# Splitting the v and feed-forward value operands of a transformer layer into high and low parts

### Which function is being tuned?

```python
h = layernorm(x)
q, k = rmsnorm(h @ wq.T + bq), rmsnorm(h @ wk.T + bk)     # per head
v = h @ wv.T + bv
x = x + softmax(mask(q k^T / 4)) v @ wo.T + bo            # causal, 64 back
h = layernorm(x); prev = shift(h, 1 token)
r  = sigmoid((mu_r * h + (1 - mu_r) * prev) @ W_r)
ka = square(relu((mu_k * h + (1 - mu_k) * prev) @ W_k))
x = x + r * (ka @ W_v)
```

### What was edited?

v and the feed-forward value product take high and low float32r parts of both operands, three instructions per 128 rows of contraction. The low part of xT is formed by VectorE from the bank that holds the transposes, and no longer by Pool from a float32 copy; ScalarE no longer makes that copy. ScalarE's square of the relu gives the high part of kact; Pool squares the relu again and subtracts the high part. The parts of kact use the buffers of the parts of xk. The constant weights are split at the start, two more of them. The core of the diff:

```diff
+        kact_hi, kact_lo = xk_hi, xk_lo
+            def square_kact(g, m):
+                pool.wait_ge(kact_hi_ready, g.after(KT, m + 1))
+                nc.gpsimd.tensor_tensor(kact[:, m, :], kact[:, m, :], kact[:, m, :], ALU.mult).then_inc(kact_ready, 1)
+            def less_high_kact(g, m):
+                pool.wait_ge(kact_ready, g.after(KT, m + 1))
+                nc.gpsimd.tensor_tensor(kact_lo[:, m, :], kact[:, m, :], kact_hi[:, m, :].bitcast(FP32),
+                                        ALU.subtract).then_inc(kact_lo_ready, 1)
 # Pool body, behind the addition of bo_all to x1
+                if ffn:
+                    for m in range(KT):
+                        square_kact(g, m)
+                    for m in range(KT):
+                        less_high_kact(g, m)
...
-                if lead:
-                    for k in range(KT):
-                        pool.wait_ge(xT_hi_ready, e.after(KT, k + 1))
-                        nc.gpsimd.tensor_tensor(xT_lo[:, k, :], xT[:, k, :], xT_hi[:, k, :].bitcast(FP32), ALU.subtract)\
-                            .then_inc(xT_lo_ready, 1)
 # ScalarE body
                         nc.scalar.activation(kact[:, m, :], bank_t[m][:, :], ACT.Relu).then_inc(relu_ready, 1)
+                for m in range(KT):
+                    if ffn:
                         act.wait_ge(relu_ready, g.after(KT, m + 1))
-                        nc.scalar.activation(kact[:, m, :], kact[:, m, :], ACT.Square).then_inc(kact_ready, 1)
+                        nc.scalar.activation(kact_hi[:, m, :], kact[:, m, :], ACT.Square).then_inc(kact_hi_ready, 1)
...
-                        nc.scalar.activation(xT[:, k, :], bank_t[k][:, :], ACT.Copy).then_inc(xT_ready, 1)
 # VectorE, constants
+            for w, w_hi, w_lo in ((w_qk, w_qk_hi, w_qk_lo), (w_k, w_k_hi, w_k_lo), (w_v, w_v_hi, w_v_lo),
+                                  (w_f, w_f_hi, w_f_lo)):
 # VectorE body
+            def low_xT(e, k):
+                dve.wait_ge(xT_hi_ready, e.after(KT, k + 1))
+                nc.vector.tensor_tensor(xT_lo[:, k, :], bank_t[k][:, :], xT_hi[:, k, :].bitcast(FP32), ALU.subtract)\
+                    .then_inc(xT_lo_ready, 1)
...
+                    if lead and n == BANKS - 1:
+                        low_xT(e, 0)
                     if attend and n % 4 == 3:
                         attended(s, t)
                 if ffn:
                     gate_kv(g, 0)
+                if lead:
+                    low_xT(e, 1)
                 if ffn:
                     gate_kv(g, 1)
 # TensorE
+            def halves_product(dst, lhs, w, done):
+                for k in range(KT):
+                    for i, (x_half, w_half) in enumerate(((0, 0), (0, 1), (1, 0))):
+                        last = nc.tensor.matmul(dst, lhs[x_half](k), w[w_half][:, k, :],
+                                                start=(k == 0 and i == 0), stop=(k == KT - 1 and i == 2))
+                last.then_inc(done, 1)
 # project_v
-                token_product(bank_p[1][:, 0:D], lambda k: xT[:, k, P * t:P * t + P], w_v, True, v_done)
+                for k in range(KT):
+                    for x_half, w_half in ((xT_hi, w_v_hi), (xT_hi, w_v_lo), (xT_lo, w_v_hi)):
+                        last = nc.tensor.matmul(
+                            bank_p[1][:, 0:D], x_half[:, k, P * t:P * t + P], w_half[:, k, :],
+                            start=(k == 0 and x_half is xT_hi and w_half is w_v_hi),
+                            stop=(k == KT - 1 and x_half is xT_lo))
+                last.then_inc(v_done, 1)
 # ffn_kv
-                token_product(kv_bank[t][:, 0:D], lambda k: kact[:, k, P * t:P * t + P], w_f, True, kv_done)
+                cols = slice(P * t, P * t + P)
+                halves_product(kv_bank[t][:, 0:D], (lambda k: kact_hi[:, k, cols], lambda k: kact_lo[:, k, cols]),
+                               (w_f_hi, w_f_lo), kv_done)
 # TensorE body, before the first ffn_kv
-                    pe.wait_ge(kact_ready, g.after(KT, KT))
+                    pe.wait_ge(kact_lo_ready, g.after(KT, KT))
```

More of the change, by code:

```diff
@@ L87, in build @@
         w_k_lo = sb("w_k_lo", [P, KT, D], FP32R)
-        w_v = sb("w_v", [P, KT, D])
+        w_v_hi = sb("w_v_hi", [P, KT, D], FP32R)
+        w_v_lo = sb("w_v_lo", [P, KT, D], FP32R)
         w_o = sb("w_o", [P, KT, D])
         w_r = sb("w_r", [P, KT, D])
-        w_f = sb("w_f", [P, KT, D])
+        w_f_hi = sb("w_f_hi", [P, KT, D], FP32R)
+        w_f_lo = sb("w_f_lo", [P, KT, D], FP32R)
         bias_p = sb("bias_p", [65, 3 * D], BF16)
@@ L109, in build @@
         x_in = sb("x_in", [P, TILES, D])
-        xT = sb("xT", [P, KT, L])
         xT_hi = sb("xT_hi", [P, KT, L], FP32R)
@@ L146, in build @@
         xn2 = kact[:, :, :].rearrange("p k (a d) -> p (k a) d", d=D)
+        kact_hi, kact_lo = xk_hi, xk_lo
         gate = sb("gate", [P, TILES, D])
         xk = gate[:, :, :].rearrange("p (k a) d -> p k (a d)", k=KT)
-        w_qk, w_k = xT, xr[:, :, 0:D]
+        w_f = gate[:, 0:2, :]
+        w_qk, w_k, w_v = x2T[:, :, 0:L], xr[:, :, 0:D], xr[:, :, D:2 * D]
         st1 = sb("st1", [P, TILES, 6])
@@ L185, in build @@
             "bo_ready", "mixed", "kvr_ready", "o_turned", "o_inverse", "o_normed", "oT_ready", "x1_ready")
-        xT_ready, sq_ready, v_ready, part0_ready, part1_ready, neg0_ready, neg1_ready = sems(
-            "xT_ready", "sq_ready", "v_ready", "part0_ready", "part1_ready", "neg0_ready", "neg1_ready")
+        sq_ready, v_ready, part0_ready, part1_ready, neg0_ready, neg1_ready = sems(
+            "sq_ready", "v_ready", "part0_ready", "part1_ready", "neg0_ready", "neg1_ready")
         x2T_ready, halves_ready, relu_ready, kact_ready, gate_ready, prob_ready = sems(
@@ L194, in build @@
         bo_done, x2T_done, k_done, r_done, kv_done = sems("bo_done", "x2T_done", "k_done", "r_done", "kv_done")
+        kact_hi_ready, kact_lo_ready = sems("kact_hi_ready", "kact_lo_ready")
         CONSTS = 12
@@ L497, in high_xk @@
                 if k == 0:
-                    if past(count := g.after(KT, 0)):
-                        act.wait_ge(k_done, count)
+                    if past(count := g.after(TILES, 0)):
+                        act.wait_ge(kv_done, count)
                 nc.scalar.activation(xk_hi[:, k, :], xk[:, k, :], ACT.Copy).then_inc(xk_hi_ready, 1)
@@ L567, in body @@
                         act.wait_ge(k_done, g.after(KT, m + 1))
-                        if m == 0:
-                            if past(count := g.after(TILES, 0)):
-                                act.wait_ge(kv_done, count)
                         nc.scalar.activation(kact[:, m, :], bank_t[m][:, :], ACT.Relu).then_inc(relu_ready, 1)
+                for m in range(KT):
+                    if ffn:
                         act.wait_ge(relu_ready, g.after(KT, m + 1))
-                        nc.scalar.activation(kact[:, m, :], kact[:, m, :], ACT.Square).then_inc(kact_ready, 1)
+                        nc.scalar.activation(kact_hi[:, m, :], kact[:, m, :], ACT.Square).then_inc(kact_hi_ready, 1)
                 if ffn:
@@ L598, in body @@
                             if past(count := e.after(TILES, 0)):
+                                act.wait_ge(qk_done, count)
                                 act.wait_ge(v_done, count)
-                        nc.scalar.activation(xT[:, k, :], bank_t[k][:, :], ACT.Copy).then_inc(xT_ready, 1)
-                        if k == 0:
-                            if past(count := e.after(TILES, 0)):
-                                act.wait_ge(qk_done, count)
                         nc.scalar.activation(xT_hi[:, k, :], bank_t[k][:, :], ACT.Copy).then_inc(xT_hi_ready, 1)
@@ L637, in _ @@
                 const(nc.vector.memset(v_mix[i][0:WINDOW, 0, :, :], 0.0))
-            for w, w_hi, w_lo in ((w_qk, w_qk_hi, w_qk_lo), (w_k, w_k_hi, w_k_lo)):
+            const(nc.vector.tensor_scalar(w_f[:, :, :], w_f[:, :, :], 0.5, None, ALU.mult))
+            for w, w_hi, w_lo in ((w_qk, w_qk_hi, w_qk_lo), (w_k, w_k_hi, w_k_lo), (w_v, w_v_hi, w_v_lo),
+                                  (w_f, w_f_hi, w_f_lo)):
                 const(nc.vector.tensor_copy(w_hi[:, :, :], w[:, :, :]))
@@ L642, in _ @@
                                               ALU.subtract))
-            const(nc.vector.tensor_scalar(w_f[:, :, :], w_f[:, :, :], 0.5, None, ALU.mult))
             const(nc.vector.tensor_copy(kact[:, :, 0:P], bv_col[:, :].rearrange("p (k o) -> p k o", o=1)
@@ L1074, in body @@
                         if front:
-                            pe.wait_ge(xT_hi_ready, f.after(KT, KT))
+                            pe.wait_ge(xT_lo_ready, f.after(KT, KT))
                         else:
```

### What did one profiled run look like?

The page is one execution under the profiler, slowest core; times in us unless marked ns, Lnnn a source line. Parts: engine busy times, 40 slices in busy tenths (PEclk is TensorE's granted clock), DMA queues, the critical chain, the costliest instruction groups (busy, mean ns, idle before and its releaser), DMA issues.

```text
span 1749.5 us, 59028 instructions
## 1 busy us (share of the span) xinstructions
PE 1660.7 (95%) x22405; PEld 1220.1 (70%) x22405; DVE 1278.2 (73%) x2969; ACT 1172.1 (67%) x2209; POOL 885.0 (51%) x828
## 2 busy tenths in 40 slices
PE   1589999999999999999999999999999999999985
PEld 1457777777777777777777777777777777777664
DVE  3677777777777777777777778777777787777752
ACT  0457766667767666777666687766677776667743
POOL 5234546455555545555555555555555546455333
PEclk9799999999999999999999999999999999999997
DMA  2322234333223433323443323344332334433220
GB/s 66 95 74 70 80 102 110 104 94 91 81 80 107 110 99 99 86 78 84 111 110 99 99 74 85 90 111 111 96 90 79 87 96 110 111 87 95 63 67 25
DMA packets 265072, 157.70 MB, mean 90 GB/s; under 512 B 16034, under 2 KB 264611, under 8 KB 264868
## 3 DMA queue, kind: packets, MB, share of 16 engines
q1 hardware_dynamic: 264868, 154.47, 32.8%
HBM read 35.40 MB, written 16.78 MB: 30 GB/s over the span
## 4 chain that ended last, share of the span: by engine, by line
PE 93%; POOL 2%; DVE 2%; issue 1%; ACT 1%; DMA 0%; SPq 0%; POOLq 0%; DVEq 0%; ACTq 0%
PE bank_p L914 20%; PE bank_p L930 10%; PE bank_o L1016 10%; PE bank_s L990 9%; PE bank_s L996 7%; PE bank_o L914 7%; PE bank_t L1039 5%; PE bank_s L966 4%; PE bank_o L974 4%; PE bank_t L907 4%; PE bank_t L1032 4%; PE bank_s L974 3%; PE bank_o L966 3%; PE bank_p L903 2%; PE bank_s L1093 1%
## 5 line engine op out<-in xcount | busy, mean ns | idle before, releaser
L584 ACT ACTIVATE prob<-bank_s 128x512 f32<-128x512 f32 x512 | 305.1, 596 | 123.0 <-PE bank_s L996 119.8
L996 PEld LDWEIGHTS bank_s<-q_st,k_st 99*128 99x128 bf16 (+1 forms) x4096 | 188.5, 100 | 80.6 <-issue 27.7
L996 PE MATMUL bank_s<-q_st,k_st 99*128 99x64 bf16 (+1 forms) x4096 | 207.2, 194 | 0.0
L379 POOL TENSOR_TENSOR parts<-rest,parts 128x512 bf16<-128x512 f32 x128 | 150.6, 1177 | 105.1 <-ACT parts L524 105.1
L990 PE MATMUL bank_s<-mask_b,ident_b 128*128 128x512 bf16 x512 | 199.6, 390 | 4.3 <-DMA q_st<-neg_p 4.3
L453 ACT ACTIVATE v_own<-bank_p 128x256 f32<-128x256 f32 x128 | 48.4, 378 | 217.9 <-PE bank_p L914 217.1
L692 DVE TENSOR_REDUCE smax<-bank_s 128x4 f32<-128x512 f32 x256 | 166.3, 681 | 20.2 <-PE bank_s L974 20.2
L692 DVE TENSOR_REDUCE smax<-bank_o 128x4 f32<-128x512 f32 x256 | 166.3, 681 | 18.4 <-PE bank_o L974 18.4
L464 ACT ACTIVATE sq<-qk 128x512 f32<-128x512 f32 x128 | 152.1, 1188 | 7.9 <-DVE qk L671 6.4
L409 POOL TENSOR_SCALAR rstd<-mv 128x4 f32<-128x4 f32 x32 | 7.4, 230 | 294.9 <-DVE mv L658 294.9
L369 POOL TENSOR_SCALAR x_in<-x_in,mv,rstd 128x256 f32<-128x256 f32 x128 | 155.9, 1225 | 0.2 <-POOL rstd L411 0.2
(11 more groups left out here) (132 smaller groups left out, 4452.6 us busy)
## 6 DMA issues: line engine op xcount, KB each, us to landing
q_st<-parts SPq DMA_DIRECT2D x384, 128.0 KB, 2.5
k_st<-parts SPq DMA_DIRECT2D x384, 128.0 KB, 2.5
x_in<-x SPq DMA_DIRECT2D x32, 512.0 KB, 3.9
x<-x SPq DMA_DIRECT2D x32, 512.0 KB, 3.5
out<-x SPq DMA_DIRECT2D x32, 512.0 KB, 2.9
q_st<-neg_p SPq DMA_DIRECT2D x96, 16.0 KB, 2.1
xT<-wqkT SPq DMA_DIRECT2D x1, 512.0 KB
w_v<-wvT SPq DMA_DIRECT2D x1, 256.0 KB
```

The costliest lines, as they stand in the source:

```text
L379: nc.gpsimd.tensor_tensor(parts[:, 2, :, P * t:P * t + P], rest[t % 2][:, :, :], parts[:, 1, :, P * t:P * t + P], ALU.subtract).then_inc(p ...
L584: nc.scalar.activation(prob[n % 3][:, :, :].rearrange("p h q -> p (h q)"), bank_s[n % 2][:, :], ACT.Exp).then_inc(prob_ready, 1)
L996: last = nc.tensor.matmul(dst[P - (hi - lo):P, WINDOW * j:WINDOW * j + WINDOW], k[0:ROWS, h, lo:hi], q[0:ROWS, h, WINDOW * i:hi], start=Fa ...
```

### How long did it take before?

| what | value |
|---|---|
| median of 3 runs | 1752.47 us |
| profiled execution, own time | 1751.31 us |
| its span | 1749.5 us |
| TensorE matmuls busy | 1660.7 us, 95% of the span |
| VectorE busy | 1278.2 us, 73% |
| ScalarE busy | 1172.1 us, 67% |
| GpSimd (Pool) busy | 885.0 us, 51% |
| chain that ended last | PE 93%, POOL 2%, DVE 2% |
| mean granted TensorE clock | 0.984 |

### What was predicted before the run?

TensorE was taken to bound the kernel, about 51.5 us per sequence. Three v products at 0.15 us less VectorE's 0.25 us save 0.2 us per sequence, 6 us over 31; less 2 us, this gave 1748 us, range 1728 to 1767.

### What happened to the run time?

Change in run time: +5.6%.

The changed kernel took 1849.58 us, the median of 4 runs (1846.95 to 1851.93), against 1751.78 us before (4 runs). It is slower: the ratio is 1.0555, with a 95% interval of 1.0539 to 1.057. The profiled execution took 1848.77 us.

The account below looks back on a forecast made before the run.

Parts of the forecast that it names:

- Pool's work fits into its idle 8.39 us: On Pool, two squares and two subtractions for the feed-forward value, about 1.27 us each, were to fit its idle time.
- Six one-pass instructions take 0.71 us: On TensorE, each v or feed-forward value product was to take 0.71 us instead of 0.86, freeing 1.2 us per sequence.
- VectorE's two passes over xT use up most of the gain: Between last attention block and second layer norm, VectorE's added 1.2 us was to leave a gain of 0.2 us per sequence.
- the next sequence's maxima: Where VectorE's remaining delay of about 0.25 us was to show; TensorE already waits 0.17 us for them.
- The sum without the failed step: Whole kernel: 0.2 us gained per sequence, 6 us over 31, less 2 us, giving 1748 us with Pool's work costing nothing.
- the start and the end: Added weight splitting at the start and the last sequence's Pool work, with nothing to hide it, were to cost 2 us.
- A weight load that does not hide, 1765 us: Rival on TensorE: at 256 columns an instruction takes 0.15 us, a product 0.9, the kernel 1765; slower overall had chance 0.35.

### Why was the prediction wrong?

The prediction was 1748 us, in a range of 1728 to 1767 us, with faster the likeliest; 1849.58 us were measured. The main cause is a collision of two engines: Pool's two squares and two subtractions for the feed-forward value run at the same time as VectorE's chain of short instructions for the reciprocal root of q and k, and each holds up one VectorE instruction for as long as it lasts, until TensorE has to wait for the normalised q and k. Without these four instructions the changed kernel took 1740.28 us; with them behind VectorE's chain, and nothing else altered, 1747.2 us; and the kernel before with four such instructions on unrelated data took 1868.42 us.

- **"Pool's work fits into its idle 8.39 us": this step failed.** The prediction put the cost of Pool's two squares and two subtractions at nothing, as Pool was idle for longer than they take; they cost 109.3 us. Whether a gap is free on the engine was asked, and it was (Pool still idles 4.45 us ahead of its next work). Not asked was what the other engines do in that gap. There VectorE works on a chain that TensorE needs soon: four instructions grew from 0.29 us to 1.01 and 1.24 us, 3.3 us together.
- **The size.** In the kernel before, the first normalised tile was done at 824.02 us (begun at 823.33 us, 0.69 us long) and its transposes began at 825.51 us, so some 1.5 us of the 3.3 us were slack. TensorE stood still for the other 2 us: 68.7 us of waiting in 31 places against 7.7 us before, 61 us more. Then came the lower clock. From the first to the second group of transposes of q and k the chain took 4.8 us (819.40 to 824.19) against 3.3 us before (825.58 to 828.89), 1.5 us per sequence or about 45 us. 61 and 45 make 106 us, an estimate, as the 1.5 us are of one sequence; the four instructions measured 109.3 us.
- **"Six one-pass instructions take 0.71 us": held.** They took 0.70 us, against 0.86 us for the four before.
- **"VectorE's two passes over xT use up most of the gain": held in kind, but put at twice its size.** The prediction let them shrink a gain of 1.2 us per sequence to 0.2 us, a loss of 1.0 us. With the collision gone, moving them back to Pool gave 17.0 us, about 0.5 us per sequence (22.8 us beside the collision). The delay also showed elsewhere: not at the next sequence's maxima, for which the changed kernel's scores waited once (3.0 us), but before the last output product (12.1 us in 32 waits for the attention output) and before the next q and k product (6.4 us in 28 waits for the residual).
- **The sum without the failed step came out by luck.** With Pool's work moved out of the way the kernel took 1747.2 us, where the prediction had 1748 us, but its terms did not measure as they were put. From one start of Pool's addition of the output bias to the next, a sequence took 51.31 us before and 50.88 us with the work moved (medians): 0.43 us saved, not 0.2. The spans of the two profiled runs differ by 6.2 us, where 32 x 0.43 us would be 13.8, so the start and the end took back some 7 us, not 2. The two errors nearly cancel.
- **What the products alone would give.** With both moves the kernel took 1730.23 us, 21 us faster than before; 8 x 0.16 us over 32 sequences would be 41 us. A sequence then takes 50.25 us, so 1.06 of the 1.28 us are kept, 34 us over 32 sequences, and some 13 us go at the start and the end. Of these, TensorE's waits show 2.3 us more for the constants at the start (25.4 instead of 23.1 us) and 2.3 us for Pool's last subtraction; the rest stays open.
- **"A weight load that does not hide, 1765 us" as the strongest way to slower:** it did not happen. The way that did was not among the rivals.

The Trainium skill, "SBUF — State Buffer", section "Who interferes with whom", states that a VectorE instruction with two SBUF inputs contends with a GpSimd instruction that reads SBUF, and that one with at most one SBUF input, outside the two-port modes, does not. The traces agree where Pool's instruction has two tensor operands: 0.29 us became 1.01 to 1.32 us, while instructions with one operand in PSUM stayed at 0.44 and 0.41 us. For a Pool instruction with one tensor operand, which reads SBUF too, they agree that the two contend, but with most of the cost on Pool's side: VectorE's chain took 0.29 to 0.37 us an instruction beside it, and Pool's 1.22 us became up to 2.44 us. Read beside the diff, that section would have pointed at the gap: the added work is two-operand work on Pool, and the chain behind the gap is two-operand work on VectorE.

### What carries over to other kernels?

Before work goes into an engine's idle gap, list what the other engines do in that gap, and above all whether VectorE runs instructions with two SBUF operands there while Pool would run two-operand ones: here a chain of short dependent instructions then advanced by one for each long Pool instruction. Place such Pool work behind the chain, by what its neighbour in Pool's order waits for; here this alone turned 1849.6 into 1747.2 us. And if TensorE is the engine that waits, count the wait and the lower clock after it.

### What did the runs show of the hardware that was not expected?

- VectorE instructions with two tensors in SBUF last as long as the two-operand Pool instruction beside them: 0.29 us became 1.01 us beside squares of 1.06 us, and 1.24 us beside subtractions of 1.3 us. Each ended about 0.15 us after the Pool instruction beside it, so one came through for each of Pool's.
- The kernel before already had a small sign of this. VectorE's L713, with two tensors in SBUF, takes 0.42 us in most tiles and 0.52 us where it begins inside a two-operand subtraction of Pool (start us, us, engine, line, operation):

```profile
840.24 1.16 POOL L379 TENSOR_TENSOR parts<-rest,parts 128x512 bf16<-128x512 f32 x1
841.16 0.52 DVE L713 TENSOR_TENSOR o_nrm<-o_tok,o_inv 128x256 f32<-128x256 f32 x1
845.68 0.42 DVE L713 TENSOR_TENSOR o_nrm<-o_tok,o_inv 128x256 f32<-128x256 f32 x1
```

- Pool's instruction with one tensor operand and values per partition left the chain at 0.29 to 0.37 us an instruction, and lengthened the first of the longer products behind it from 0.68 to 0.93 us. Pool itself was slower in exchange: 1554 ns in the mean and up to 2.44 us for the added ones, where the same form normalises x in about 1225 ns in the kernel before.
- VectorE instructions with one operand in PSUM and the other in SBUF (0.44 and 0.41 us) and a transpose of one SBUF tensor (0.45 us) were not held up beside Pool's subtractions.
- 1.90 us without work on TensorE were followed by 4.60 us at a granted clock of 0.63 in the mean, from 1.00 before, 3.0 us of them at 0.50 (1.2 GHz), so that a wait of 2 us cost 3.5 us.
- A float32r product of 128x128 by 128x256 took 0.117 us in a row of six (0.70 us), load included, and one with 512 columns 0.232 us (1.39 us for six). Half the columns take half the time, so at 256 columns the weight load still hides.
